# Three stages of a four-layer model on one core: split lengths in one cross attention, another order of work in the next, and ternary weights quantized in chunks

## What was changed

In xattn1 the logarithm and the exponential of the lengths become two functions, placed after different units, and the work that uses them moves by a unit. In xattn2 TensorE's list has the next scores first and the transposes of the probabilities last, one unit later; ScalarE has both halves of the exponentials in front; the buffer of scores grows from two units to three. In ffn2 the weights are rounded, quantized, turned and copied in six chunks, the first ahead of the loop and the others inside its first group, and the loop is `gated_ffn`, which the first layer's feed-forward stage uses already; `gated_loop` goes. The diff also moves a definition, left out here.

```diff
@@ -1016,174 +1016,6 @@
...
-def gated_loop(k, w1, w2, w3, F, after, rms_eps=None):
...
@@ -2359,9 +2200,11 @@
                                           [:, :, :, 16 * e:16 * e + 16], ACT.Copy)
                 last.then_inc(v_ready.sem, 1)
 
-            def lengths(g, n):
+            def logs(g, n):
                 act.wait_ge(*sums_taken(g, 2 - n))
                 act.activation(inv[:, n], inv[:, n], ACT.Ln).then_inc(logs_ready.sem, 1)
+
+            def lengths(g, n):
                 act.wait_ge(*logs_ready(g, 2 - n))
                 act.activation(inv[:, n], inv[:, n], ACT.Exp, scale=-0.5).then_inc(inverse_ready.sem, 1)
 
@@ -2374,19 +2217,25 @@
                                    k.ps[:, 2 * half:2 * half + 2, :], ACT.Exp, scale=ALPHA).then_inc(probs_ready.sem, 1)
 
             act.wait_ge(*own)
+            logs(0, 1)
             lengths(0, 1)
             act.wait_ge(*padding_set(0, 1))
             values(0)
+            logs(0, 0)
             lengths(0, 0)
             for m in range(GROUPS * U):
                 g, u = m // U + 1, m % U
                 exponentials(m)
                 if g <= last_group:
-                    if u == 1:
+                    if u == 2:
+                        logs(g, 1)
+                    if u == 3:
                         lengths(g, 1)
-                    if u == 3:
+                    if u == 4:
+                        logs(g, 0)
+                    if u == 5:
                         lengths(g, 0)
-                    if u == 5:
+                    if u == 6:
                         values(g)
 
         @block.vector
@@ -2715,7 +2565,7 @@
     PAIRS = MH // 2
     W = PAIRS // 4
     U = TG * W
-    nS = 2
+    nS = 3
     LAT, ROPE, SWAP = range(3)
     wh = k.sb("wh", [MQ, 3, PAIRS, P], F32R)
     wl = k.sb("wl", [MQ, 3, PAIRS, P], F32R)
@@ -2895,13 +2745,12 @@
                 for n in range(U + 2):
                     if n < U:
                         exponentials(n, 0)
+                        exponentials(n, 1)
+                    if n >= 2:
+                        copy_out(n - 2)
                     if 1 <= n <= U:
                         copy_probs(n - 1, 0)
                         copy_probs(n - 1, 1)
-                    if n < U:
-                        exponentials(n, 1)
-                    if n >= 2:
-                        copy_out(n - 2)
                 norm.scalar(act, i + 1)
 
         @block.vector
@@ -2973,14 +2822,15 @@
                     if n < U:
                         scale(n, 0)
                         scale(n, 1)
+                    if n >= 5 and n % W == 1:
+                        add((n - 5) // W)
+                    if n < U:
                         find_max(n, 0)
                         find_max(n, 1)
                     if 1 <= n <= U:
                         normalize(n - 1)
                     if n == 5:
                         norm.normalize(dve, i + 1)
-                    if n >= 5 and n % W == 1:
-                        add((n - 5) // W)
                 chain(dve.memset(k.spare[:, :], 0.0))
                 dve.wait_ge(*x_added(i, TG))
                 dve.sem_inc(norm.step_open.sem, 1)
@@ -3072,18 +2922,18 @@
                 scores(0)
                 pe.wait_ge(*lat_ready(i, PAIRS))
                 scores(1)
-                for n in range(U + 2):
-                    if n < U:
-                        turn_probs(n, 0)
-                        turn_probs(n, 1)
+                for n in range(U + 3):
                     if n + 2 < U:
                         scores(n + 2)
+                    if 2 <= n <= U + 1:
+                        weigh(n - 2)
+                    if n == U + 1:
+                        norm.tensor(pe, i + 1)
+                    if n >= 3:
+                        project_out(n - 3)
                     if 1 <= n <= U:
-                        weigh(n - 1)
-                    if n == U:
-                        norm.tensor(pe, i + 1)
-                    if n >= 2:
-                        project_out(n - 2)
+                        turn_probs(n - 1, 0)
+                        turn_probs(n - 1, 1)
 
 
 
@@ -3101,68 +2951,132 @@
 
 def phase_ffn2(k, arena, own, after):
     nc = k.nc
-    n_all = 2 * TF // P * D + KC * TF
+    N = TF // P
     n_up = 2 * TF // P * D
-    G = n_all // TGRP
+    UPS, DOWNS = 4, 2
+    CHUNKS = UPS + DOWNS
+    CW = 4 * D
+    CG = CW // TGRP
     w1 = k.sb("w1", [P, KC, 2 * TF], F32R)
-    w3 = k.sb("w3", [P, TF // P, D], F32R)
-    keep = k.phase_ctx
-    with ExitStack() as prep:
-        k.phase_ctx = prep
-        raw = arena[:, 0:n_all].rearrange("p (g n) -> p g n", n=TGRP)
-        w = k.sb("w", [P, G, TGRP], BF16)
-        r = k.sb("r", [P, G, TGRP], BF16)
-        q = k.sb("q", [P, G, TGRP], BF16)
-        scale_f = k.sb("scale_f", [P, G, 1])
-        scale = k.sb("scale", [P, G, 1], BF16)
-        inv = k.sb("inv_scale", [P, G, 1])
-        quantized = Signal(k, "quantized")
-        rounded = Signal(k, "rounded")
-        steps = Signal(k, "prep_steps")
-        flat = w[:, :, :].rearrange("p g n -> p (g n)")
-        up = flat[:, 0:n_up].rearrange("p (r n) -> p r n", n=D)
-        down = flat[:, n_up:n_all].rearrange("p (r n) -> p r n", n=TF)
-        jobs = []
-        for c in range(KC):
+    w3 = k.sb("w3", [P, N, D], F32R)
+    xh = k.sb("xh", [P, KC, T], F32R)
+    xl = k.sb("xl", [P, KC, T], F32R)
+    norm = Norm(k, (7, 6), (xh, xl))
+    w = k.sb("w", [P, CHUNKS, CW], BF16)
+    ratio = k.sb("ratio", [P, CW], BF16)
+    code = k.sb("code", [P, CW], BF16)
+    scale = k.sb("scale", [P, CHUNKS, CG, 1], BF16)
+    total = k.sb("total", [P, CHUNKS, CG, 1])
+    inv = k.sb("inv_scale", [P, CHUNKS, CG, 1])
+    rounded = Signal(k, "rounded")
+    quantized = Signal(k, "quantized")
+    turned = Signal(k, "turned")
+    copied = Signal(k, "copied")
+    steps = Signal(k, "prep_steps")
+    up = arena[:, 0:n_up].rearrange("p (b c j n) -> p b c j n", b=2, c=UPS, j=2)
+    down = arena[:, n_up:n_up + KC * TF].rearrange("p (r c n) -> p r c n", r=KC, c=DOWNS)
+    into_w1 = w1.rearrange("p c (b n) -> p c b n", b=2)
+    banks = [k.psum[b][:, :].bitcast(BF16) for b in (0, 1)]
+
+    def raw(c):
+        return up[:, :, c] if c < UPS else down[:, :, c - UPS]
+
+    def rows(c):
+        if c < UPS:
+            return w[:, c].rearrange("p (b j n) -> p b j n", b=2, j=2)
+        return w[:, c].rearrange("p (r n) -> p r n", r=KC)
+
+    def sync(sp):
+        pass
+
+    def copy(act, c):
+        act.wait_ge(*turned(0, c + 1))
+        if c < UPS:
+            act.activation(into_w1[:, :, :, c * D:(c + 1) * D], banks[c % 2][:, 0:CW].rearrange("p (c b n) -> p c b n", c=KC, b=2),
+                           ACT.Copy).then_inc(copied.sem, 1)
+        else:
+            at = 4 * (c - UPS)
+            act.activation(w3[:, at:at + 4, :].rearrange("p f n -> p (f n)"), banks[c % 2][:, 0:CW],
+                           ACT.Copy).then_inc(copied.sem, 1)
+
+    def scalar(act):
+        act.wait_ge(*own)
+        for c in range(CHUNKS):
+            act.activation(rows(c), raw(c), ACT.Copy).then_inc(rounded.sem, 1)
+            if c == 2:
+                norm.scalar(act, 0)
+        copy(act, 0)
+
+    def scalar_step(act, f):
+        if f in (2, 4, 6):
+            copy(act, f // 2)
+        if f == N:
+            copy(act, 4)
+            copy(act, 5)
+
+    def turn(pe, c):
+        pe.wait_ge(*quantized(0, c + 1))
+        if c >= 2:
+            pe.wait_ge(*copied(0, c - 1))
+        r = rows(c)
+        for h in range(KC):
             for b in range(2):
-                jobs.append(([(up[:, 8 * b + j, c * P:(c + 1) * P], j * P) for j in range(8)],
-                             w1[:, c, b * TF:(b + 1) * TF], TF))
-        for b in range(2):
-            jobs.append(([(down[:, j, f * P:(f + 1) * P], (f - 4 * b) * D + j * P)
-                          for f in range(4 * b, 4 * b + 4) for j in range(KC)],
-                         w3[:, 4 * b:4 * b + 4, :].rearrange("p f n -> p (f n)"), 4 * D))
-        turn, copy = turn_weights(k, jobs, {0: quantized(0, 1)})
-        bc = [P, G, TGRP]
-        with nc.Block() as block:
-            @block.scalar
-            def _(act):
-                act.wait_ge(*own)
-                act.activation(w[:, :, :], raw, ACT.Copy).then_inc(rounded.sem, 1)
-                copy(act)
-
-            @block.tensor
-            def _(pe):
-                turn(pe)
-
-            @block.vector
-            def _(dve):
-                chain = Chain(dve, steps)
-                dve.wait_ge(*rounded(0, 1))
-
-                chain(dve.tensor_reduce(scale_f[:, :, 0], w[:, :, :], AX.X, ALU.add, apply_absolute_value=True))
-                chain(dve.tensor_scalar(scale[:, :, :], scale_f[:, :, :], 1.0 / TGRP, None, ALU.mult))
-                chain(dve.tensor_scalar(scale[:, :, :], scale[:, :, :], 1e-8, None, ALU.max))
-                chain(dve.reciprocal(inv[:, :, :], scale[:, :, :]))
```

(99 more changed lines are left out.)

9 lines of the change are left out of this document (removed).

## What the kernel has to compute

```python
    def _L1_xattn_ref(q, k, v):
        N_HEAD = 8
        ALPHA = 5.0
        EPS = 1e-12

        def _l2norm(x, axis):
            n = jnp.sqrt(jnp.sum(x * x, axis=axis, keepdims=True))
            return x / jnp.maximum(n, EPS)
        B, D, Tq = q.shape
        Tk = k.shape[-1]
        Dv = v.shape[-2]
        h = N_HEAD
        d = D // h
        dv = Dv // h
        qh = q.reshape(B, h, d, Tq)
        kh = k.reshape(B, h, d, Tk)
        vh = v.reshape(B, h, dv, Tk)
        qn = _l2norm(qh, axis=-2)
        kn = _l2norm(kh, axis=-2)
        qk = ALPHA * jnp.einsum('bhdq,bhdk->bhqk', qn, kn)
        sm = jax.nn.softmax(qk, axis=-1)
        out = jnp.einsum('bhqk,bhdk->bhdq', sm, vh)
        return out.reshape(B, Dv, Tq)
    def _L2_xattn_ref(q, kv, seg_id, W_kvc, W_dq, W_uq, W_qr, W_uk, W_kr, W_uv, W_o):
        B, Lq, Lk = (2, 512, 128)
        Q_DIM, KV_DIM = (256, 256)
        H, HD = (16, 128)
        KVC, QC, R = (64, 96, 64)
        LOOKBACK = 8
        NEG = -1e+30

...
        b, lq, _ = q.shape
        lk = kv.shape[1]
        kv_c = kv @ W_kvc
        q_c = q @ W_dq
        q_nope = (q_c @ W_uq).reshape(b, lq, H, HD).transpose(0, 2, 1, 3)
        q_rope = (q_c @ W_qr).reshape(b, lq, H, R).transpose(0, 2, 1, 3)
        k_nope = (kv_c @ W_uk).reshape(b, lk, H, HD)
        v = (kv_c @ W_uv).reshape(b, lk, H, HD)
        k_rope = kv_c @ W_kr
        q_rope = _rope(q_rope, lq)
        k_rope = _rope(k_rope, lk)
        scale = 1.0 / np.sqrt(HD + R).astype(np.float32)
        scores = (jnp.einsum('bhqd,bkhd->bhqk', q_nope, k_nope) + jnp.einsum('bhqr,bkr->bhqk', q_rope, k_rope)) * scale
        k_ids = jnp.arange(lk)[None, None, :]
        qs = seg_id[:, :, None]
        good = (k_ids <= qs) & (k_ids >= qs - LOOKBACK)
        scores = jnp.where(good[:, None, :, :], scores, NEG)
        attn = jax.nn.softmax(scores, axis=-1)
        out = jnp.einsum('bhqk,bkhd->bqhd', attn, v).reshape(b, lq, H * HD)
        return out @ W_o
    def _L2_ffn_ref(x, w_gate_up, w_proj):
        GROUP_SIZE = 64

        def ternary_quant(w_fp32, g=GROUP_SIZE):
            """Per-group ternary quantization with straight-through estimator, in bf16 (matches torch)."""
            w = w_fp32.astype(jnp.bfloat16)
            w_g = w.reshape(-1, g)
            scale = jnp.clip(jnp.mean(jnp.abs(w_g), axis=-1, keepdims=True), 1e-08, None)
            q = jnp.clip(jnp.round(w_g / scale), -1, 1)
            w_hat = (q * scale).reshape(w.shape)
            return w + jax.lax.stop_gradient(w_hat - w)

        def rms_norm(x):
            eps = jnp.finfo(x.dtype).eps.astype(jnp.float32)
            xf = x.astype(jnp.float32)
            inv = jax.lax.rsqrt(jnp.mean(xf * xf, axis=-1, keepdims=True) + eps)
            return (xf * inv).astype(x.dtype)
        wq_gu = ternary_quant(w_gate_up)
        gu = jnp.einsum('bsd,hd->bsh', x, wq_gu)
        gate, up = jnp.split(gu, 2, axis=-1)
        h = jax.nn.silu(gate) * up
        hn = rms_norm(h)
        wq_p = ternary_quant(w_proj)
        return jnp.einsum('bsh,dh->bsd', hn, wq_p)
    ...
    x = x + _L1_xattn_ref(_layernorm(x, axis=-1), ctx_2048, ctx_2048)
    ...
    x = x + _L2_xattn_ref(_layernorm(x, axis=-1), ctx_2048, itok_BxS_0_1023, L2_xattn_W_kvc, L2_xattn_W_dq, L2_xattn_W_uq, L2_xattn_W_qr, L2_xattn_W_uk, L2_xattn_W_kr, L2_xattn_W_uv, L2_xattn_W_o)
    x = x + _L2_ffn_ref(_layernorm(x, axis=-1), L2_ffn_w_gate_up, L2_ffn_w_proj)
```

## Where the time went without the edit

| What | Value |
|---|---|
| time, median of 3 runs (lowest to highest) | 2686.22 us (2675.97 to 2693.6) |
| the profiled execution's own time, its span | 2672.96 us, 2671.2 us |
| TensorE matmul busy | 2229.9 us (83%) |
| VectorE busy | 1538.1 us (58%) |
| ScalarE busy | 1238.1 us (46%) |
| TensorE while the ternary weights are made (1720 to 1774 us) | 12.15 us busy of 54 us, granted clock 0.59 |
| TensorE in one group of ffn2 (1816 to 1848 us) | 30.90 us busy of 32 us, granted clock 1.00 |
| VectorE in the same group | 16.70 us busy |

### Profiler output for the unedited kernel

The page is one execution under the profiler, slowest core; times in us unless marked ns, Lnnn a source line. Parts: engine busy times, 40 slices in busy tenths (PEclk is TensorE's granted clock), DMA queues, the critical chain, the costliest instruction groups (busy, mean ns, idle before and its releaser), DMA issues. The chain is left out here.

```text
span 2671.2 us, 47176 instructions
## 1 busy us (share of the span) xinstructions
PE 2229.9 (83%) x18862; PEld 1628.9 (61%) x18865; DVE 1538.1 (58%) x2902; ACT 1238.1 (46%) x2456; POOL 253.7 (9%) x239
## 2 busy tenths in 40 slices
PE   7979798999798887899779888749889764899996
PEld 5634366566454555556556566538656544899996
DVE  3534576555555555777555666475466535667773
ACT  2246534443553222555435644624368411566663
POOL 0010000000200000000000000000100000344442
PEclk9989999899898988999989999869889755899998
DMA  2010010000100002000010010000000022666663
GB/s 89 30 61 9 2 60 32 0 1 1 68 2 30 0 0 62 1 1 1 1 28 9 0 55 0 0 32 0 0 1 2 33 67 73 205 202 197 206 212 104
DMA packets 62537, 125.37 MB, mean 47 GB/s; under 512 B 15960, under 2 KB 45273, under 8 KB 62201
## 3 DMA queue, kind: packets, MB, share of 16 engines
q1 hardware_dynamic: 53530, 110.83, 12.3%
q0 software_dynamic: 8832, 12.06, 2.2%
HBM read 109.18 MB, written 15.80 MB: 47 GB/s over the span
## 5 line engine op out<-in xcount | busy, mean ns | idle before, releaser
L248 PE MATMUL ps<-all_xnT,all_w 128*128 128x512 f32 (+2 forms) x496 | 261.0, 665 | 9.9 <-DVEq L1991 6.3
L256 PE MATMUL ps<-ffn_xh,ffn_wh 128*128 128x256 f32 x644 | 184.8, 287 | 1.5 <-DVE ffn_xl L4018 1.5
L256 PE MATMUL ps<-ffn_xh,ffn_wl 128*128 128x256 f32 x644 | 183.1, 284 | 0.0
L256 PE MATMUL ps<-ffn_xl,ffn_wh 128*128 128x256 f32 x644 | 183.0, 284 | 0.0
L210 POOL TENSOR_TENSOR all_rstd<-all_mv,all_cst 128x4 f32<-128x4 f32 x52 | 10.6, 204 | 1803.1 <-DVE all_mv L193 1742.7
L248 PEld LDWEIGHTS ps<-all_xnT,all_w 128*128 128x128 f32 (+2 forms) x496 | 95.4, 207 | 121.5 <-issue 109.2
L4013 DVE TENSOR_TENSOR ffn_wl<-ffn_fresh,ffn_wh 128x1792 fp32r<-128x1792 f32 x69 | 139.4, 2023 | 26.2 <-ACT ffn_wh L3891 21.1
L2008 DVE SCALAR_TENSOR_TENSOR attn_xc<-attn_cx,all_w,attn_xc 128x512 f32<-128x512 f32 (+1 forms) x144 | 107.5, 750 | 66.2 <-ACT attn_xc L1858 62.8
L263 PE MATMUL ps<-all_w,all_xnT 128*128 128x256 f32 (+3 forms) x384 | 116.5, 450 | 13.2 <-ACT ffn_vec L2583 8.6
L256 PEld LDWEIGHTS ps<-ffn_xh,ffn_wh 128*128 128x128 f32 x644 | 124.4, 193 | 1.9 <-DVE ffn_xl L4018 1.9
L256 PEld LDWEIGHTS ps<-ffn_xl,ffn_wh 128*128 128x128 f32 x644 | 124.3, 193 | 0.0
(11 more groups left out here) (439 smaller groups left out, 5653.4 us busy)
## 6 DMA issues: line engine op xcount, KB each, us to landing
ffn_fresh<-in_l3f_w SPq DMA_DIRECT2D x69, 896.0 KB, 4.6
all_w<-in_ctxT SPq DMA_DIRECT2D x8, 512.0 KB, 6.2
xattn_ctxT<-in_ctxT SPq DMA_DIRECT2D x8, 512.0 KB, 4.5
all_x<-in_x_rows SPq DMA_DIRECT2D x4, 512.0 KB, 7.3
all_x<-x_seq SPq DMA_DIRECT2D x4, 512.0 KB, 5.3
all_w<-in_ctx SPq DMA_DIRECT2D x4, 512.0 KB, 4.1
all_w<-in_l2x_o SPq DMA_DIRECT2D x1, 2048.0 KB, 9.4
all_w<-in_l2f_up SPq DMA_DIRECT2D x1, 2048.0 KB, 9.1
```

Source lines behind the costliest of these rows:

```text
L248: last = pe.matmul(out, w[:, c, n0:n1], k.xnT[:, c, a:b], start=start and c == 0, stop=stop and c == KC - 1)
L256: last = pe.matmul(out, a, b, start=start and n == 0, stop=stop and n == 2)
```

## Measured

The edit saved 3.4% of the run time.

The changed kernel takes 2589.24 us (median of 4 runs, 2583.01 to 2592.56) where the kernel before takes 2681.09 us beside it (4 runs, 2673.01 to 2693.6): a ratio of 0.9659, interval 0.963 to 0.9688, or some 92 us less.

What follows compares the result with a forecast made beforehand. The prediction took the limit to be TensorE or ScalarE waiting in its list for VectorE, not busy TensorE time. Gains of 21 (ffn2), 36 (xattn2) and 13 us (xattn1) sum to 70: 2686 less 70 is 2616 us, range 2590 to 2645.

Steps and rivals of the forecast that it cites:

- the waits that the prediction named: xattn2: TensorE waiting 4.4, 3.4, 2.4, then 0.5 us per unit for probabilities; xattn1: ScalarE waiting 26.1 us for sums.
- the price of a group in that stage: xattn2: about 12 us off each of four groups, 2 to 3 given back; 9 per group, 36 in all.
- the slowed matmuls: xattn2: transposes after TensorE's waits taking 1.97 instead of 1.26 us, counted within the about 12 us per group.
- the extra step at the group's end: xattn2: one more step closing each group, claimed to give back 2 to 3 us.
- the later groups of the ternary stage: ffn2: squares summed on VectorE instead of TensorE, a group of 32 us taking about 29; 9 us gained.
- The head of that stage: ffn2: stage start to first group's output matmuls in 64 to 66 us against 79, by chunking; 12 us gained.
- The second layer's cross attention: xattn1: ScalarE's 26.1 us of waits in six places mostly vanish when moved by a unit; half taken, 13 us.

## Looking back

### Why the prediction was wrong in size

The direction was right, and in both cross attentions the waits that the prediction named went. The gain was 92 us where 70 were forecast, so the time fell just below the range. (Some 5 of the 27 us between the forecast 2616 and the measured 2589 are the kernel before, which took 2681 us beside the new one and not 2686.)

**The main cause of the measured gain is the new order of TensorE's list in the third layer's cross attention**: that stage went from 389.6 to 338.7 us, 51 of the 92. With TensorE's and VectorE's old lists put back, and the third buffer and ScalarE's new list kept, it took 389.0 us, and the kernel 2636 us; with VectorE's old list alone put back 338.6 us, and the kernel 2584 us. The two differ in TensorE's list alone. With the scores in front, VectorE and ScalarE have the next unit's softmax to do while TensorE weighs and projects the one before. The order needs its company: with ScalarE's old list the stage took 397.7 us (the kernel 53 us slower), and with two buffers of scores instead of three 362.6 us (19 us slower). Only VectorE's changed list brings nothing.

**The step that failed first was the price of a group in that stage.** The prediction took 12 us off per group for TensorE's waits for the probabilities and the slowed matmuls behind them, and gave 2 to 3 us back for the extra step at the group's end: 9 per group, 36 in all. A group got some 12.7 us shorter (79.3 instead of 91.9 to 92.1 us). TensorE's waits in the first group (total us, times, longest), before and then after, are ahead of the transposes, and then ahead of weighing, scores and transposes:

```profile
PE ps L3048 <- DVE xattn_sc L2962: 12.4, 8, 4.4
```

```profile
PE ps L2906 <- ACT all_w L2737: 3.0, 4, 0.8
PE ps L2889 <- DVE xattn_sc L2798: 2.2, 3, 1.4
...
PE ps L2898 <- DVE xattn_sc L2811: 0.3, 1, 0.3
```

From the first scores of one group to those of the next (window, length, TensorE's busy time, weight loads, VectorE, ScalarE, GpSimd, granted clock, DMA share and GB/s), again before and after:

```profile
1384.72:1476.65 91.93, 77.77 (x525) 56.51 (x525) 55.73 (x110) 46.97 (x165) 1.21 (x2) 0.94 0.02 6
```

```profile
1382.28:1461.61 79.33, 71.99 (x524) 53.50 (x524) 55.33 (x110) 44.69 (x165) 1.21 (x2) 1.00 0.02 7
```

The waits alone are 12.4 us, about all that was taken off, and of these 6.9 are gained net: 5.5 us of other waits stand in their place, 3.0 of them the forecast ones at the end of the group, so the 2 to 3 us given back were too few. What was left with next to no price is the second term, which the prediction named itself, the slowed matmuls: the same work keeps TensorE busy for 71.99 instead of 77.77 us, 5.8 us less in a group and about 23 in the stage, at a granted clock of 1.00 instead of 0.94. Both together are some 12.7 us, not 9. Two errors of opposite sign, 5.8 us left out and some 3 too few given back, partly cancel, and that the 36 us came as near to 51 as they did is in part luck.

**The second was the later groups of the ternary stage**, put at 29 us each instead of 32 because VectorE now adds the squares. They take 25.6: three groups, 19 us gained instead of 9. The prediction held that the limit is nowhere TensorE's busy time, but here it was: busy for 30.9 of 32 us before and 24.2 of 25 after. What went is the sums of squares, by TensorE's rows for one group before (1816 to 1848 us) and after (1757 to 1782 us; busy us, mean ns, idle before):

```profile
L1155 PE MATMUL ps<-all_cst,ffn_sq 128*128 128x1 f32 x64 | 7.6, 240 | 0.0
```

```profile
L1183 PE MATMUL ps<-all_cst,ffn_sq_sum 128*128 128x1 f32 x8 | 1.1, 253 | 0.4 <-DVE ffn_sq_sum L1116 0.4
```

That is 6.5 us of TensorE's time, against 6.2 by which a group got shorter. VectorE does not hold it back: it is busy for 19.7 us in a window of 25, and its additions trail the products that TensorE waits for. The prediction gives no working for its 29 us, so what it charged the other 3 us to stays open. No run put the old loop back; this is read from the traces.

**The head of that stage was over-counted, and for the wrong reason.** The prediction gave 12 us to making five of six chunks inside the first group (its own figures, 64 to 66 us against 79, would give 13 to 15). From the stage's start to the first output matmul the change gained 8.6 us, and with all six chunks made ahead of the loop it takes 70.9 us instead of 71.2, the kernel 2590.8 us instead of 2589.2. So the overlap is worth nothing. The first matmul does start 40 us earlier, as forecast, and then waits for chunks: inside the loop VectorE has the loop's own products to make between the chunks and is busy without a break of more than 0.2 us from the first chunk to 69 us after the stage's start, and with all chunks ahead it is through with them after 51 us, and TensorE's projections follow in 17. What was gained came mostly from the new loop's shorter projections, 17.3 us in the kernel with all chunks ahead and 23.8 before. A chunk also costs more than the 6.5 us assumed. VectorE's timeline of the changed kernel:

```profile
1679.30 1.22 DVE L3060 TENSOR_REDUCE ffn_total<-ffn_w 128x16 f32<-128x1024 bf16 x1
...
1681.05 1.22 DVE L3063 TENSOR_TENSOR ffn_ratio<-ffn_w,ffn_inv_scale 128x1024 bf16<-128x1024 bf16 x1
1682.31 0.43 DVE L3064 TENSOR_SCALAR ffn_code<-ffn_ratio 128x1024 bf16<-128x1024 bf16 x1
1682.77 1.23 DVE L3065 SCALAR_TENSOR_TENSOR ffn_code<-ffn_ratio,ffn_code 128x1024 bf16<-128x1024 bf16 x1
...
1686.01 0.69 DVE L3068 TENSOR_TENSOR ffn_w<-ffn_w,ffn_code 128x1024 bf16<-128x1024 bf16 x1
1686.74 1.29 DVE L240 TENSOR_TENSOR ffn_xl<-ps,ffn_xh 128x512 fp32r<-128x512 f32 x2
```

From 1679.30 to 1686.74 it is 7.44 us, six times 44.6 where the whole took 34.8 before (1733.5 to 1768.3 us). Part of this is the short instructions on the scales, which are paid six times (0.5 us each time, 3.0 in all, against 1.3 before). The step that fuses a comparison with the subtraction takes 1.23 us where the two it replaces come, by the trace before, to (1.76 + 3.36) / 6 = 0.85 per chunk.

The Trainium skill, "VectorE: DVE Perf Modes", section "The perf-mode tier table", gives 16-bit operands four results per cycle in a scalar operation, two in one of two tensors and one in a reduction. The rows of 0.43, 0.69 and 1.22 us agree. The operation with the spread-out scale (1.22) and the fused one (1.23) run as slowly as the reduction.

**The second layer's cross attention was sized about right**: 13 us forecast, 15.3 measured (150.5 to 135.2 us). The prediction took half of the 26.1 us that ScalarE waits for the sums, without a working for the half. Over the whole stage this wait fell from 31.9 to 5.9 us, and ScalarE's wait for scores rose from 29.5 to 40.7. That part of the wait would come back was foreseen; that half was the right share was a guess that fitted, and so in part luck. No run put this part back alone, so that the moves did it is read from the traces, and which of them did is not shown.

### What to carry to other kernels

When units are pipelined over engines that each work off a list in order, put the work that feeds the others' next unit first and the work that waits for them last, and reorder every engine's list together: one left in its old order can cost all of the gain. Price such a change by the length of a whole round, from one landmark to the same landmark in the next, head and tail included, and not by adding up waits: what comes in their place counts, and so do the matmuls that ran slowed behind them. Before splitting a preparation to overlap it, ask which engine is the limit until its results are needed: if the engine that makes the preparation also has its own part in the loop and is busy throughout, as VectorE here, the overlap can buy nothing.

### Not expected of the hardware

An idle time of TensorE can cost more than itself, where the clock granted after it is lower. In xattn2 before, the transposes behind waits of 3.4 us and more took 1.97 us, and the granted clock over the first of them (1393 to 1395 us) was 0.50, the lower level of 1.2 GHz; behind waits of 2.40 and 0.48 us they took 1.26 us, at 1.00 or 2.4 GHz (1410 to 1417 us). With ScalarE's old list the clock was 0.57 over the 4 us behind a wait of 2.84 us, and the output matmuls there took 3.66 instead of 1.99 us. Part of what the new order gains is this: the 5.8 us of busy time less in a group, at a granted clock of 1.00 instead of 0.94.

The first stage, the same in all eight kernels traced here, ended between 137.4 and 144.9 us, so a difference of two profiled executions can be off by 8 us through it alone. The lengths of single stages say more: the third layer's cross attention took 338.7 us in both kernels that have it as changed, and 338.6 with VectorE's addition in its old place. They are not exact either. The second layer's, the same in the seven kernels with the change, took 135.1 to 137.5 us, and the ternary stage, the same in six of them, 155.3 to 157.2.
